# A decoder block on eight cores: cross-attention's output in two banks, x on ScalarE's queue, the token scales' products later

### Which function is being tuned?

```python
x = x + attn(layernorm(x), w_qkv, w_proj)      # 16 heads of 16, causal; all four weights ternary,
                                               # activations rounded to 8 bits per token:
    # weight_quant(w): s = 1/mean(|w|); clip(round(w*s), -1, 1)/s
    # act_quant(x):    s = 127/max(|x|, per token); round(x*s)/s
x = x + xattn(layernorm(x), ctx, Wq, Wk, Wv, Wo, gq, gk)   # 16 heads of 128, rms norm on q and k
    # out = softmax(q k^T / sqrt(128)) v;  return out.reshape(..., 2048) @ Wo
x = x + ffn(layernorm(x), W_base, b_base, A_s, B_s, A_r, B_r, W_router, b_router)
    # x W_base + b + (x A_s) B_s + sum over the best 2 of 6 experts of gate_e (x A_r[e]) B_r[e]
```

### What was edited?

Cross output goes to two banks, 128 columns in each; x2 is added and its statistics are taken half by half. The router's products of ones move to another bank. x is loaded through ScalarE's queue, ahead of its table load. ScalarE takes the first block's magnitudes before the first layer norm's logarithm, and 352 instead of 160 columns of the third block. The products that spread the tokens' scales (`a_tok`) stand behind the sums and the transposes of `xq`; the warm-ups ahead of the four sums go from 0, 2, 2, 0 to 0, 2, 1, 0, and the three ahead of the sign products are gone.

```diff
--- before.py
+++ after.py
@@ -49,13 +49,12 @@
 
 WARM_UP = 10
 WARM_MASKS = 1
-WARM_SUMS = 2
-WARM_SIGNS = 3
+WARM_SUMS = (0, 2, 1, 0)
 LN_EPS = 1e-5
 RMS_EPS = 1e-5
 QUANT_MIN = 1e-5
 QMAX = 127.0
-ACT_SHARE = 160
+ACT_SHARE = 352
 ROUND = 1.5 * 2.0**23
 MASKED = -1e30
 LEAST = 2.0**-126
@@ -172,7 +171,7 @@
         c_neg = sb("c_neg", [P, 1])
         r_neg = sb("r_neg", [P, E])
         lg_raw = sb("lg_raw", [P, E])
-        c_st = sb("c_st", [P, 6])
+        c_st = sb("c_st", [P, KT, 6])
         c_mv = sb("c_mv", [P, 2])
         c_ln = sb("c_ln", [P, 1])
         c_r0 = sb("c_r0", [P, 1])
@@ -274,6 +273,7 @@
             eng.wait_ge(late_read, LATE.index(fill) + 1)
 
         score_banks = (ring[2], pair[1])
+        out_banks = (small, pair[0])
         query_banks = (at[0], ring[1])
         halves = [slice(b * SEQ, (b + 1) * SEQ) for b in range(PAIR)]
 
@@ -299,7 +299,6 @@
             def key_weights(i):
                 sp.dma_start(Wk_sb[:, i * half:(i + 1) * half], Wk[:, i * half:(i + 1) * half]).then_inc(ld_wk[i], 16)
 
-            sp.dma_start(x_sb[:], x).then_inc(ld_x, 16)
             for i in range(3):
                 sp.dma_start(w_raw[:, i], w_selfT[i]).then_inc(ld_self[i], 16)
             sp.dma_start(ctxT_sb[:], ctxT).then_inc(ld_ctx, 16)
@@ -384,6 +383,7 @@
 
         @block.scalar
         def _(act):
+            act.dma_start(x_sb[:], x).then_inc(ld_x, 16)
             act.preload_act_table_set("natural_log_exp_and_others")
 
             def weight_magnitudes(i):
@@ -441,20 +441,20 @@
                     last.then_inc(Eb_r, 1)
 
 
+            weight_magnitudes(0)
             act.wait_ge(cst_zero, 1)
             act.wait_ge(a_mv_r, 1)
             act.activation(a_ln[:], a_mv[:, 1:2], ACT.Ln, bias=eps_col[:]).then_inc(a_ln_r, 1)
             act.wait_ge(a_ln_r, 1)
             act.activation(a_sd[:], a_ln[:], ACT.Exp, scale=0.5).then_inc(a_sd_r, 1)
             act.activation(a_r0[:], a_ln[:], ACT.Exp, scale=-0.5).then_inc(a_r0_r, 1)
-            weight_magnitudes(0)
             weight_magnitudes(1)
             weight_magnitudes(2)
+            act.wait_ge(xq_tp, 1)
+            act.activation(flat(xqT[:]), at[0][:].bitcast(BF16)[:, 0:KT * P], ACT.Copy).then_inc(xqT_r, 1)
             act.wait_ge(a_row_mm, 1)
             act.activation(a_row[:], ring[0][:, 0:P], ACT.Copy).then_inc(a_row_r, 1)
             act.activation(a_both[:], ring[0][:, P:P + PAIR], ACT.Copy).then_inc(a_both_r, 1)
-            act.wait_ge(xq_tp, 1)
-            act.activation(flat(xqT[:]), at[0][:].bitcast(BF16)[:, 0:KT * P], ACT.Copy).then_inc(xqT_r, 1)
             act.wait_ge(q_mm, 1)
             act.activation(flat(qTa[:, 0:2]), query_banks[0][:, 0:2 * P], ACT.Copy).then_inc(qTa_r, 1)
             weight_magnitudes(3)
@@ -803,11 +803,13 @@
             late_read_out("o6")
 
 
-            dve.wait_ge(out_mm, 1)
-            dve.tensor_tensor(x2[:], small[:, 0:DIM], x1[:], ALU.add).then_inc(x2_r, 1)
-            dve.wait_ge(x2_r, 1)
-            dve.bn_stats(c_st[:], x2[:]).then_inc(c_st_r, 1)
-            dve.wait_ge(c_st_r, 1)
+            for k in range(KT):
+                cols = slice(k * P, (k + 1) * P)
+                dve.wait_ge(out_mm, k + 1)
+                dve.tensor_tensor(x2[:, cols], out_banks[k][:, 0:P], x1[:, cols], ALU.add).then_inc(x2_r, 1)
+                dve.wait_ge(x2_r, k + 1)
+                dve.bn_stats(c_st[:, k, :], x2[:, cols]).then_inc(c_st_r, 1)
+            dve.wait_ge(c_st_r, 2)
             dve.bn_aggr(c_mv[:], c_st[:]).then_inc(c_mv_r, 1)
             dve.wait_ge(x2_tp, 2)
             dve.tensor_copy(x2T[:, 1, :], at[1][:, 0:P]).then_inc(x2T_r, 1)
@@ -816,7 +818,7 @@
             dve.tensor_scalar(c_nw[:, 0:1], c_mv[:, 1:2], LN_EPS, -0.5, ALU.add, ALU.mult).then_inc(c_nw_r, 1)
             dve.wait_ge(router_mm, 1)
             dve.wait_ge(c_neg_r, 1)
-            dve.tensor_scalar(r_neg[:], pair[0][:, 0:E], c_neg[:], None, ALU.mult).then_inc(r_neg_r, 1)
+            dve.tensor_scalar(r_neg[:], ring[2][:, 0:E], c_neg[:], None, ALU.mult).then_inc(r_neg_r, 1)
             dve.wait_ge(c_nw_r, 1)
             dve.wait_ge(c_r0_r, 1)
             dve.scalar_tensor_tensor(c_nw[:, 1:2], c_r0[:], c_nw[:, 0:1], c_r0[:], ALU.mult,
@@ -976,11 +978,12 @@
 
                 pe.wait_ge(q_ms_r, 2)
                 for hp in range(first, end):
-                    for b in range(PAIR):
-                        last = pe.matmul(small[halves[b], 0:DIM], PTb[:, hp, halves[b]], VWo[:, hp, b, :],
-                                         start=hp == 0, stop=hp == HP - 1)
-                if end == HP:
-                    last.then_inc(out_mm, 1)
+                    for k in range(KT):
+                        for b in range(PAIR):
+                            last = pe.matmul(out_banks[k][halves[b], 0:P], PTb[:, hp, halves[b]],
+                                             VWo[:, hp, b, k * P:(k + 1) * P], start=hp == 0, stop=hp == HP - 1)
+                        if hp == HP - 1:
+                            last.then_inc(out_mm, 1)
 
 
             pe.wait_ge(warm_r, 1)
@@ -991,17 +994,9 @@
                 pe.matmul(score_banks[half][:], ident_b[:], mask[:].unsqueeze(1).to_broadcast([P, HP, SEQ]), start=True,
                           stop=False, skip_group_check=True)
             warm(WARM_MASKS, pair[0])
-            pe.wait_ge(a_tok_r, 1)
-            pe.matmul(ring[0][:, 0:P], a_tok[:].to_broadcast([P, P]), ident[:], start=True, stop=True)
-            for b in range(PAIR):
-                for q in range(2):
-                    last = pe.matmul(ring[0][halves[q], P + b:P + b + 1], ident[:, halves[b]], a_tok[:],
-                                     start=True, stop=True)
-            last.then_inc(a_row_mm, 1)
             pe.wait_ge(ones_r, 1)
             for i in range(4):
-                if i in (1, 2):
-                    warm(WARM_SUMS, pair[0])
+                warm(WARM_SUMS[i], pair[0])
                 if i < 3:
                     pe.wait_ge(wsum_r, i + 1)
                 else:
@@ -1012,7 +1007,13 @@
             for k in range(KT):
                 last = pe.transpose(at[0][:].bitcast(BF16)[:, k * P:(k + 1) * P], xq[:, k * P:(k + 1) * P], ident_b[:])
             last.then_inc(xq_tp, 1)
-            warm(WARM_SIGNS, pair[0])
+            pe.wait_ge(a_tok_r, 1)
+            pe.matmul(ring[0][:, 0:P], a_tok[:].to_broadcast([P, P]), ident[:], start=True, stop=True)
+            for b in range(PAIR):
+                for q in range(2):
+                    last = pe.matmul(ring[0][halves[q], P + b:P + b + 1], ident[:, halves[b]], a_tok[:],
+                                     start=True, stop=True)
+            last.then_inc(a_row_mm, 1)
 
 
             pe.wait_ge(xqT_r, 1)
@@ -1157,10 +1158,10 @@
             pe.wait_ge(ld_ffn, 48)
             pe.wait_ge(late_read, len(LATE))
             for k in range(KT):
-                last = pe.matmul(pair[0][:, 0:E], ones[:], Wh_sb[:, k, LOW:HCOLS], start=k == 0, stop=k == KT - 1)
+                last = pe.matmul(ring[2][:, 0:E], ones[:], Wh_sb[:, k, LOW:HCOLS], start=k == 0, stop=k == KT - 1)
             last.then_inc(router_mm, 1)
-            pe.wait_ge(x2_r, 1)
             for k in range(KT):
+                pe.wait_ge(x2_r, k + 1)
                 pe.transpose(at[k][:, 0:P], x2[:, k * P:(k + 1) * P], ident[:]).then_inc(x2_tp, 1)
             for k in range(KT):
                 pe.matmul(pair[1][:, k * P:(k + 1) * P], x2[:, k * P:(k + 1) * P], ident[:], start=k == 0, stop=False,
```

### Where does the old version spend its time?

The page is one execution under the profiler, slowest core; times in us unless marked ns, Lnnn a source line. Parts: engine busy times, 40 slices in busy tenths (PEclk is TensorE's granted clock), DMA queues, the critical chain, the costliest instruction groups (busy, mean ns, idle before and its releaser), DMA issues.

```text
span 58.8 us, 1527 instructions; the slowest of 8 cores (58.3 to 58.8 us)
## 1 busy us (share of the span) xinstructions
PE 53.9 (92%) x577; PEld 39.2 (67%) x577; DVE 38.3 (65%) x117; ACT 30.8 (52%) x93; POOL 13.5 (23%) x37
## 2 busy tenths in 40 slices
PE   1999998999999999999999999999999999996900
PEld 0333674967663999647999999959666666694400
DVE  3769235997977999799964148274994540488630
ACT  5325442025799444686263664997389634057100
POOL 6883000000036993009329000000000000000400
PEclk9999999999999999999999999999999999999998
DMA  0693998999999999999840000000000000000002
GB/s 0 187 103 155 312 277 191 304 366 309 321 362 309 348 312 323 332 293 324 267 163 32 0 11 0 0 0 0 11 0 0 0 0 0 0 0 0 0 0 89
DMA packets 3302, 8.38 MB, mean 143 GB/s; under 512 B 496, under 2 KB 1120, under 8 KB 3296
## 3 DMA queue, kind: packets, MB, share of 16 engines
q1 hardware_dynamic: 3296, 8.30, 48.6%
HBM read 8.17 MB, written 0.13 MB: 141 GB/s over the span
## 4 chain that ended last, share of the span: by engine, by line
PE 90%; DVE 2%; issue 1%; ACT 1%; DVEq 0%
PE bank L927 13%; PE bank L939 12%; PE bank L873 10%; PE bank L895 6%; PE bank L883 6%; PE bank L980 6%; PE bank L948 4%; PE bank L1027 3%; PE bank L958 3%; PE bank L910 3%; PE bank L1046 2%; PE bank L972 2%; PE bank L1073 2%; PE bank L1093 2%; PE bank L991 1%; PE bank L1009 1%
## 5 line engine op out<-in xcount | busy, mean ns | idle before, releaser
L927 PE MATMUL bank<-Wo_sb,vT 128*64 128x256 f32 x64 | 8.4, 388 | 0.0
L873 PE MATMUL bank<-warm_in 128*128 128x512 bf16 x18 | 7.1, 533 | 1.2 <-DVE warm_in L608 1.2
L939 PE MATMUL bank<-xc2T,Wq_sb 128*128 128x128 f32 x64 | 7.9, 276 | 0.0
L939 PEld LDWEIGHTS bank<-xc2T,Wq_sb 128*128 128x128 f32 x64 | 7.5, 192 | 0.4 <-issue 0.4
L358 POOL TENSOR_TENSOR k_sq<-k_tok 128x512 f32<-128x512 f32 x4 | 4.7, 1187 | 12.8 <-ACT k_tok L410 12.8
L437 ACT ACTIVATE Pb<-bank,b_shift,q_ss 128x64 f32<-128x64 f32 x16 | 6.3, 412 | 1.2 <-DVE b_shift L773 1.2
L382 POOL TENSOR_TENSOR x2b<-x,bias_sb 128x256 f32<-128x256 f32 x1 | 0.7, 726 | 22.0 <-DVE gate L848 22.0
L927 PEld LDWEIGHTS bank<-Wo_sb,vT 128*64 128x64 f32 x64 | 4.0, 136 | 2.4 <-issue 1.1
L365 POOL TENSOR_TENSOR k_tok<-k_tok,k_ss 128x512 f32<-128x512 f32 x4 | 4.1, 1039 | 5.9 <-DVE k_ss L541 5.9
L749 DVE COPY qT<-bank 128x512 f32<-128x512 f32 x4 | 2.8, 692 | 3.7 <-PE bank L939 3.7
L873 PEld LDWEIGHTS bank<-warm_in 128*128 128x128 bf16 x18 | 2.2, 135 | 3.8 <-issue 2.5
(11 more groups left out here) (191 smaller groups left out, 104.3 us busy)
## 6 DMA issues: line engine op xcount, KB each, us to landing
Wo_sb<-Wo SPq DMA_DIRECT2D x4, 512.0 KB, 15.2
Wq_sb<-Wq SPq DMA_DIRECT2D x4, 512.0 KB, 14.9
Wk_sb<-Wk SPq DMA_DIRECT2D x2, 512.0 KB, 8.2
Wv_sb<-Wv SPq DMA_DIRECT2D x2, 512.0 KB, 10.7
w_raw<-w_selfT SPq DMA_DIRECT2D x3, 256.0 KB, 4.9
ffn_sb<-ffn_w SPq DMA_DIRECT2D x1, 374.0 KB, 17.1
wp_raw<-w_projT SPq DMA_DIRECT2D x1, 256.0 KB, 9.4
bias_sb<-ffn_bias SPq DMA_DIRECT2D x1, 131.0 KB, 16.9
```

The source lines that it names most:

```text
L873: pe.matmul(to[:], warm_in[:, 0:P], warm_in[:], start=True, stop=True)
L927: last = pe.matmul(dst[halves[q], b * DIM:(b + 1) * DIM], vT[:, 2 * hp + q, halves[b]], Wo_sb[:, 2 * hp + q, :], start=True, stop=True)
L939: last = pe.matmul(at[j % 2][:, q * P:(q + 1) * P], Wq_sb[:, j, k, q * XD:(q + 1) * XD], xc2T[:, k, :], start=k == 0, stop=k == KT - 1)
```

### How long did it take before?

| What | Value |
|---|---|
| Time, median of 3 runs | 60.78 us (60.55 to 64.89) |
| The profiled execution's own time | 60.6 us |
| Span of its slowest core | 58.8 us (cores 58.3 to 58.8) |
| Busy: TensorE, VectorE, ScalarE | 53.9 us (92%), 38.3 us (65%), 30.8 us (52%) |
| TensorE in the chain that ended last | 90% |
| The first ten warm-ups, in that chain | from 1.19 us, 4.45 us |
| ScalarE's magnitudes of 512 columns of the second block of w_qkv | from 6.57 us, 0.63 us |
| The first sign written by VectorE, in the chain | from 9.60 us |
| Products of the signs (32), in the chain | from 10.23 us, 2.02 us |
| Cross output, in the chain | 1.73 us from 44.78 us, 1.73 us from 48.97 us |
| Granted clock of TensorE, mean over a core | 0.992 to 1.000 |

### What happened to the run time?

The kernel now needs 0.81% less time.

The kernel after took 60.2 us (median of 7 runs, 59.91 to 61.91) against 60.72 us before (60.51 to 64.89, 7 runs): a ratio of 0.9919, interval 0.989 to 0.9948, so about 0.5 us faster. The profiled execution took 60.08 us, its slowest core 58.3 us where it was 58.8. Medians here hold every execution, while a ratio compares only executions that count as fast, and in some of the experiments these too have cores whose granted clock had fallen.

What follows compares the result with a forecast made beforehand. TensorE was taken to set the end nearly everywhere, so only the front and the end counted: 60.78 us minus 0.7, plus 0 to 0.1, gave 60.0 us, 8 times in 10 between 59.3 and 60.7 us.

Steps and rivals of the forecast that it cites:

- The main cause, as forecast: Front, ahead of the weight threshold: the four sums of magnitudes end at 8.35 to 8.75 us, 0.5 to 0.9 us sooner.
- the token scales' products: Front, TensorE: 0.35 and 0.33 us said to stand between ScalarE's last magnitudes and the sums, to be put behind the sums.
- The dropped warm-up: Front, TensorE: one warm-up fewer ahead of the third sum, where two warm-up pairs of 0.45 us stood before the sums' end.
- The moved products: Front, TensorE: the token scales' products fit into the 0.9 us in which it waits for the first signs anyway.
- The weights were to land up to 0.38 us earlier: Front, SyncE's queue: freed of the 0.38 us of x's issue, it may land the weights up to that much earlier.
- The step that was mis-sized at the front: Front, last magnitudes: the last partial sum is there at about 8.05 us if the landing moves, 8.45 us if not.
- the later weights have room: Behind the front: loads of later weights delay nothing, so the 0.5 to 0.9 us gained on the sums reaches the end.
- a loss of 0 to 0.2 us by the split output: End, cross output: twice the passes of half the length lose 0 to 0.2 us; nothing else was expected there.
- The slower way out: Sign products and first scores: TensorE at half speed doubles some 2.8 us, giving about 62.8 us; slower by over 2%: 0.09.

### Why was the prediction right, and which step was mis-sized?

The forecast was 60.0 us from 60.78, nearly all of it from the front; the kernel took 60.2 against 60.72, ratio 0.9919. That it came so near is in part luck: in a later set the same kernel took 61.71 us on the median (60.94 before), outside the range of 59.3 to 60.7 us, because the granted clock of single cores fell more often. Cores at the full clock took 58.19 us there on the mean against 58.62 before, so the front's gain held, at 0.43 us.

**The main cause, as forecast: TensorE's queue is empty when the last sum of magnitudes comes, and that sum comes a little sooner.** The sums behind the weight threshold ended at 8.69 us on the slowest core instead of 9.28, and the last operation began 0.58 us sooner (55.46 against 56.04). On the mean of eight cores the sums were done 0.79 us sooner. Of this 0.44 us is TensorE's queue (the distance from the last magnitudes fell from 0.79 to 0.35 us) and 0.35 us the magnitudes themselves, done at 7.88 instead of 8.23. In two other profiled executions with the same front it was less: 0.45 us (0.37 the queue, 0.08 the magnitudes) and 0.49 us (0.33 and 0.16). With x's load put back on SyncE's queue the last magnitudes were done as late as before (8.24 us) and the sums still 0.28 us sooner, so the order on TensorE's queue gains without the load. The forecast set the token scales' products between the last magnitudes and the sums; in the chain before they had ended at 7.60 us, before ScalarE's last magnitudes began at 7.83, and held the sums up only by way of the warm-ups and earlier sums behind them. The dropped warm-up counts for little in this: with one more ahead of each of two sums, cores at the full clock took 58.22 us against 58.19. ScalarE's larger share of the third block, and its taking the first block before the logarithm, were not tried by themselves.

**The moved products were to fit into TensorE's wait for the first signs:** so they did; they ended at 9.42 us and the signs at 9.51.

**The weights were to land up to 0.38 us earlier, since x's issue no longer went ahead of theirs:** ScalarE began on the third block 0.40 us sooner on the slowest cores compared, and on the mean 0.86 us sooner in the first profiled execution, 0.42 and 0.41 in the two others. So it was about the issue, and once more than that; whether the weights also gained because x's transfer gave way is not shown. What the forecast did not reckon with is that x, issued at the same moment, landed later: its statistics began 1.38 us later on the mean (4.67 against 3.29). The Trainium skill, page "DMA: Bandwidth & Descriptors", section "Issuing engines are not separate DMA queues", says that loads from several engines run on the same 16 DMA engines and interleave, so that a second issuer saves only issue time. The trace agrees with the sharing: x took 3.9 us from issue to landing on the mean of eight cores, where it had 2.5.

**The step that was mis-sized at the front is when the last magnitudes are there.** The forecast counted ScalarE's part alone, which ends last on the slowest core (8.02 us). On 7 of the 8 cores VectorE ended last, because its 160 columns stood behind its work on the late x, and on five of them the chain that ended last now begins with x's load. On the mean the last magnitudes were done 0.42 us behind ScalarE's own, and 0.25 and 0.16 us in the other two executions. The forecast put this at nothing. It also held that the later weights have room; on one core of each of the three executions TensorE now waited 0.3 to 0.5 us for Wk, which it did on none before. Both go the way of a gain of 0.5 us where 0.7 was forecast, though no run took either away by itself.

**What kept the late x from costing more is the order on TensorE's queue.** With x on ScalarE's queue and all else as before the kernel took 64.64 us, against 60.82: the token scales' products, still ahead of the sums, waited for x, and the sums were done at 10.51 us. With the kernel after and only those products put back ahead of the sums it took 65.57 us. Most of either loss is the clock, since cores that kept it took only 0.66 and 0.33 us longer than before.

**At the end nothing was expected but a loss of 0 to 0.2 us by the split output:** the two halves of the output's products took 1.75 us each time for 1.73 before. With one bank put back the end took 7.55 us against 7.57. The split costs 0.02 us there.

**The slower way out was mis-sized too.** The forecast named it rightly: with thinner warm-ups TensorE may fall to half speed for the sign products, and on a core that fell these took 3.57 us instead of 2.01. It gave a kernel slower by over 2% a chance of 0.09 and took 2.8 us as the price, for the kernel as a whole. The clock did fall, core by core: on 1 of 56 core spans at first, on 12 of 56 with one bank put back and on 15 of 96 in the later set, where the kernel after took 61.71 us on the median against 60.94 before, 1.3% longer. Before it happened on 1 of the 224 on record. In the later set 13 of the 15 had a mean granted clock near 0.972 and took 59.6 to 61.5 us, two near 0.944 took 61.3 and 61.4, and those at the full clock 58.19 on the mean: 1.4 to 3.3 us. One such core in eight sets the time of the execution, so the 0.5 us gain holds only where none falls. That the edits bring it about is shown by the kernel before with x's load alone moved: the clock fell on 26 of 48 core spans against none of 88 in the same set. TensorE's instructions are the same there and only its waits are longer, so the waits are the likely link. Putting the products back ahead of the sums in the kernel after made it wait longer still, and 42 of 48 fell. That added warm-ups cure it (3 of 48, with hardly less idle time) is not shown.

### What carries over to other kernels?

In these kernels an operation that waits holds up all that stands behind it on its engine, so filler and side products go where the engine waits anyway, and ahead of a late operand only what is sure to be done by then. When a load is moved to another queue, ask what lands later for it and who stands behind that. Here moving x without the order on TensorE's queue cost 3.8 us, and the order without the move 1.3 us (62.08 against 60.82); the first was mostly, the second wholly the clock, as cores that kept it took 0.66 us longer and 0.15 us less than before. An engine that no longer bounds a stretch waits there, and on TensorE that wait cost 1.4 to 3.3 us on a core where the clock fell, for a gain of 0.5 us; count the granted clock over all cores and several executions, since the slowest core sets the time.

### What did the runs show of the hardware that was not expected?

The clock falls core by core, in the same kernel and execution: with x back on SyncE, cores 5 and 7 ended at mean clocks of 0.971 and 0.972 and six others at 0.995 or above. After waits of 0.54 and 0.23 us with work between them, the granted clock of one core was 0.51, 0.50 and 0.50 in the three microseconds from 10 us on, which is the lower of TensorE's two levels, 1.2 GHz instead of 2.4. The same 32 products then took 3.57 us instead of 2.01. TensorE was at the full clock through these waits and until about 10 us. The Trainium skill, page "TensorE: Matmul & The Clock Gate", section "What's actually happening", says that the low clock is the default and activity lifts it; the counts agree, 1 of 224 core spans where the front was filled and 42 of 48 where TensorE waited longest.

Over kernels the falls go with the waiting, and within a kernel they need not. Between 5 and 10 us TensorE was idle for 0.26 us before, 0.66 to 0.97 us in three executions with the new front, 1.18 with x back on SyncE, 1.47 with x alone moved and 1.65 with the products put back (means of eight profiled cores); the clock fell on 1 of 224, 28 of 208, 10 of 40, 26 of 48 and 42 of 48 core spans. Yet with x alone moved one core waited 2.59 us for the token scales and kept the full clock, while two others of the same execution fell after waits of 1.20 and 1.38 us.

Two loads issued at the same moment on two queues do not land as one might order them: x, 128 KB at 0.73 us on ScalarE's queue, took 3.9 us to landing beside the weights on the mean of eight cores, against 2.5 us at the head of SyncE's queue.
